# Storing the projection's parts in one DMA for both sides, pairing heads in columns, and loading two heads first from two queues

## The chip, the cores and the metric

The kernel runs as one program on the 8 cores of one Trainium2 chip. Each core works alone on half of one of four sequences' outputs (cores 2n and 2n + 1 share sequence n and both compute its first attention in full). The metric is the device time in microseconds of the slowest core.

## The reference, cut to what matters

The model is a chain of four residual blocks on x (4, 1024, 128): attention with 16 heads of 8 elements, a gated feed-forward, a second attention with 16 heads of 64 elements, and the feed-forward again. Only the first block is touched:

```python
qkv = (layernorm(x) @ w_qkv).reshape(B, L, 3, H, Dh)        # H = 16, Dh = 8
attn = softmax(q @ k.T * Dh ** -0.5 + phi_bias(L))
out = (attn @ v) @ w_proj + b_proj
x = x + out
```

## The kernel before, in words

`project_a` is the first projection. SP loads x in two halves and the weights. VectorE (DVE) normalizes each half (`variance`, `normalize`), TensorE (PE) turns it and multiplies by the q and k weights, and each of q and k ("side") is split into three bf16 parts whose sum is the fp32 value: part 0 by ScalarE (ACT), parts 1 and 2 from the rest, by ACT, DVE and GpSimd (POOL). In the tile `parts` a row is one element of one head, so a head's 8 elements are spread over 8 partitions, 16 apart. They go through DRAM to be regrouped: `store(part)` writes both sides of a part out, and `load_parts` reads them back into `aa_q` and `aa_k`, where 48 partitions (6 blocks of 8 elements) hold what one head needs for a product that is exact to three parts. Even heads lie in partitions 0 to 50, odd heads in 64 to 114. Meanwhile POOL clears the two tiles `aa_vst` (the second lies in `wb_big`) by a memset each, and ACT and DVE fill them with v (`weigh_values`, L193, and the loop at L251).

`load_parts` is called for two groups of heads. Group 0, heads 0 to `A_FIRST` - 1 = 3, is loaded at the end of `project_a`; group 1, heads 4 to 15, at the start of `attend_a`. Each call for a group makes 12 DMAs: 3 steps over the rows (8, 16 and 24 rows at a time, `A_RUNS`), 2 sides, even and odd heads. Between the two functions stand a barrier of all engines and the clearing of semaphores (`restart`).

`attend_a` works on 8 pairs of heads p. TensorE computes q k for 16 tiles of a pair (L1034, into `aa_psM`) and DVE takes each row's maximum (L930). These maxima are turned (L1063), copied (L947), and sent by two small DMAs into rows 48 to 50 of `aa_q`, from where the score product (L1027) subtracts them. ACT then takes the exponent (L912), and TensorE multiplies by v (L1091). The order on TensorE is written out by hand: 16 tiles of pair 0, 8 filler products (`keep_busy`, L1054), the turn, 3 tiles of pair 1, 8 fillers, and then pair 0's scores with the rest of pair 1's maxima between them. Pair 2's first tile comes in the middle of that (at kb = 6). Before the first tile of a pair, `free_for` waits until the pair's group has landed:

```python
if tile == 0:
    pe.wait_ge(loaded[2 * p // A_FIRST > 0], NLOAD)     # NLOAD = 12 * 16
```

With `A_FIRST = 4` heads, pairs 0 and 1 wait for group 0, and pairs 2 to 7 for group 1. SP sends out `prefetch` DMAs for later stages between those of the maxima.

## Time and profile before

| | |
|---|---|
| time, median of 3 runs | 623.0 us (622.47 to 623.84) |
| the profiled execution's own time | 623.83 us |
| its span on the slowest core, core 5 | 621.9 us |
| spans of the other cores | 618.4 to 620.4 us |
| TensorE busy / mean granted clock on core 5 | 528.5 us (85%) / 0.904 |
| first tile of pair 0, first exponent (core 5) | 30.01 us, 56.90 us |

The profile is of one execution. The 1.9 us between its time and its span lie outside what the trace covers. Times in rows are microseconds from the start of the span of the core shown (core 5 unless said otherwise). The bracket at a row's end is the idle time of the engine ahead of it and what ended it. Timeline rows merge neighbours of one line (x6 is six instructions in that stretch), and an issue row on SPq is the time the queue spent on issuing, not the transfer.

### The profile page before, as it was taken

How to read it: one execution, taken by the hardware profiler on the slowest of the kernel's cores; microseconds unless marked ns; L12 is line 12 of the kernel's file. 1: busy time of each engine (PE TensorE's matmuls, PEld its weight loads, DVE VectorE, ACT ScalarE, POOL GpSimd, SP SyncE). 2: the span in 40 equal slices, each digit the busy share in tenths (PEclk: the TensorE clock that was granted, in tenths of full speed). 3: DMA queues.
4: the chain of work that ended last, by engine and by line, in shares of the span. 5: the costliest groups of instructions: out<-in, count | busy, mean ns of one | idle time of the engine just before them, and what ended most of it. 6: DMA issues, size and time to landing. Idle time of an engine off the chain costs nothing. (4 is left out here: it accounts for less than half of the span.)

```text
span 621.9 us, 15742 instructions; the slowest of 8 cores (618.4 to 621.9 us)
## 1 busy us (share of the span) xinstructions
PE 528.5 (85%) x6254; PEld 323.4 (52%) x6254; DVE 466.1 (75%) x845; ACT 418.9 (67%) x823; POOL 293.5 (47%) x381
## 2 busy tenths in 40 slices
PE   3258998998998897686967999998979999999865
PEld 2102232332233233453435798897448788889844
DVE  4597889897898302674997799985997689896374
ACT  2502788796787881544774689899777388989551
POOL 4120554553555551350872466664772266656172
PEclk9655799997899997896996799999989699999997
DMA  4494201000000005602355100000255100000710
GB/s 117 153 136 115 107 7 38 2 2 3 2 1 8 3 1 189 218 2 40 62 107 103 19 4 4 3 4 18 50 107 111 19 4 3 3 6 4 227 45 18
DMA packets 28282, 32.02 MB, mean 51 GB/s; under 512 B 6317, under 2 KB 23863, under 8 KB 27455
## 3 DMA queue, kind: packets, MB, share of 16 engines
q1 hardware_dynamic: 28209, 31.01, 20.3%
q8 instruction: 51, 0.84, 0.5%
q14 instruction: 22, 0.18, 0.1%
HBM read 21.63 MB, written 1.84 MB: 38 GB/s over the span
## 5 line engine op out<-in xcount | busy, mean ns | idle before, releaser
L912 ACT ACTIVATE aa_prob<-aa_psS 128x512 f32<-128x512 f32 x256 | 139.6, 596 | 59.4 <-PE aa_psS L1027 57.6
L930 DVE TENSOR_REDUCE aa_mx<-aa_psM 128x2 f32<-128x1024 f32 x128 | 148.8, 1218 | 19.5 <-PE aa_psM L1034 18.6
L1781 ACT ACTIVATE tb_hi<-b_psS 128x512 f16<-128x512 f32 x144 | 87.9, 610 | 31.1 <-PE b_psS L1677 25.8
L1833 POOL TENSOR_TENSOR tb_lo<-tb_full,tb_hi 128x512 f16<-128x512 f32 x64 | 73.9, 1157 | 71.2 <-ACT tb_full L1781 70.6
L1338 DVE TENSOR_REDUCE tb_nm<-b_psM 128x1 f32<-128x512 f32 (+7 forms) x128 | 92.1, 752 | 12.0 <-PE b_psM L1315 10.5
L1034 PE MATMUL aa_psM<-aa_k,aa_q 48*128 48x512 bf16 x256 | 79.0, 439 | 23.7 <-DVE aa_mx L930 12.2
L870 POOL TENSOR_TENSOR aa_prob<-aa_prob,aa_near 128x256 f32<-128x256 f32 x64 | 46.7, 730 | 96.3 <-ACT aa_prob L912 96.2
L1676 PE MATMUL b_psS<-tb_qa,tb_ka 128*128 128x128 f16 x576 | 90.1, 223 | 2.3 <-DMA tb_qb<-tb_turned 0.6
L1677 PE MATMUL b_psS<-tb_qb,tb_kb 94*128 94x128 f16 x576 | 89.7, 223 | 0.0
L1781 ACT ACTIVATE tb_full<-b_psS 128x512 f32<-128x512 f32 x144 | 87.9, 611 | 0.0
L1027 PE MATMUL aa_psS<-aa_q,aa_k 51*128 51x512 bf16 x256 | 83.2, 404 | 3.5 <-DMA aa_q<-aa_mT 3.4
L1854 DVE TENSOR_TENSOR tb_lo<-tb_full,tb_hi 128x512 f16<-128x512 f32 x80 | 56.1, 701 | 17.6 <-ACT tb_full L1781 17.0
L1711 PE MATMUL b_psO<-tb_v,tb_hi 128*128 128x65 f16 x576 | 66.5, 194 | 0.9 <-POOL tb_lo L1833 0.9
L1713 PE MATMUL b_psO<-tb_v,tb_lo 128*128 128x65 f16 x576 | 66.7, 194 | 0.0
L1712 PE MATMUL b_psO<-tb_v,tb_hi 128*128 128x64 f16 x576 | 66.4, 192 | 0.0
L1676 PEld LDWEIGHTS b_psS<-tb_qa,tb_ka 128*128 128x128 f16 x576 | 56.0, 100 | 5.6 <-ACT tb_full L1781 3.4
L1677 PEld LDWEIGHTS b_psS<-tb_qb,tb_kb 94*128 94x128 f16 x576 | 57.4, 100 | 0.0
L1313 PE MATMUL b_psM<-tb_kc,tb_qb 91*128 91x512 f16 x192 | 53.9, 355 | 3.6 <-DVE tb_nm L1338 1.5
L1711 PEld LDWEIGHTS b_psO<-tb_v,tb_hi 128*128 128x128 f16 x576 | 54.2, 98 | 4.5 <-ACT tb_full L1781 1.0
L1712 PEld LDWEIGHTS b_psO<-tb_v,tb_hi 128*128 128x128 f16 x576 | 53.0, 98 | 0.8 <-issue 0.3
L1713 PEld LDWEIGHTS b_psO<-tb_v,tb_lo 128*128 128x128 f16 x576 | 53.0, 97 | 0.0
L1091 PE MATMUL aa_psO<-aa_prob,aa_vst 128*32 128x256 f32 (+1 forms) x576 | 43.8, 389 | 1.3 <-ACT aa_oT L901 1.3
(259 smaller groups left out, 1065.4 us busy)
## 6 DMA issues: line engine op xcount, KB each, us to landing
tw<-in_tw_dram SPq DMA_DIRECT2D x2, 2048.0 KB, 13.4
perm<-in_perm_dram SPq DMA_DIRECT2D x1, 2048.0 KB, 11.6
tb_kb<-tb_ka SPq DMA_DIRECT2D x8, 256.0 KB, 4.6
tb_ka<-tb_ka SPq DMA_DIRECT2D x8, 256.0 KB, 3.9
tb_qa<-in_tw_dram SPq DMA_DIRECT2D x1, 2048.0 KB, 9.9
tb_ka<-in_tw_dram SPq DMA_DIRECT2D x1, 2048.0 KB, 16.9
parts<-pa_parts SPq DMA_DIRECT2D x6, 256.0 KB, 2.5
tb_qb<-tb_qa SPq DMA_DIRECT2D x6, 256.0 KB, 3.4
```

The source lines that it names most:

```text
L912: nc.scalar.activation(prob[:, kb % 4, h, half * 512:half * 512 + 512], psS[(at * 4 + 2 * half + h) % 3][:], ACT.Exp).then_inc(exp_done, 1)
L930: v.tensor_reduce(mx[:, tile % 2, :, tile // 2], psM[which][:].rearrange("p (h q) -> p h q", h=2), AX.X, ALU.max, negate=True).then_inc(us ...
L1027: mm.matmul(psS[at % 3][:], head(k, rows[h], i * 2 + h, kb * P, (kb + 1) * P), head(q, rows[h], i * 2 + h, half * 512, half * 512 + 512), ...
L1034: return mm.matmul(psM[which][:, h * 512:h * 512 + 512], head(q, qk_rows[h], p * 2 + h, qb * P, (qb + 1) * P), head(k, qk_rows[h], p * 2 + ...
L1338: ins = v.tensor_reduce(nm[:, q:q + 1], M[:, col:col + (q + 1) * P], AX.X, ALU.max, negate=True)
L1676: m.matmul(out, row("ka", P, n, *keys), row("qa", P, n, *queries), start=True, stop=False)
L1677: ins = m.matmul(out, row("kb", B_ROWS, n, *keys), row("qb", B_ROWS, n, *queries), start=False, stop=(q != kb))
L1711: m.matmul(out, hi[:, r, cols], v1, start=False, stop=False, skip_group_check=True)
L1712: m.matmul(out[:, 0:DB], hi[:, r, cols], v2, start=False, stop=False, skip_group_check=True)
L1713: ins = m.matmul(out, lo[:, r, cols], v1, start=False, stop=(q == kb), skip_group_check=True)
L1781: a.activation(to[:, r, :], psS[(par + u) % 2][:], ACT.Exp).then_inc(s["exp_done"], 1)
L1833: p.tensor_tensor(lo[:, r, :], full[:, r, :], hi[:, r, :], ALU.subtract).then_inc(s["lo_pool"], 1)
```

## The change

Five things change.

1. `store(part)` issues one DMA of 128 x 2 x 1024 for both sides, where it issued two of 128 x 1024, so 3 stores in place of 6. Each `stored` semaphore is awaited at 16.
2. `aa_q` and `aa_k` hold 8 columns of 1024 (pairs) in place of 16 (heads): an even and an odd head share the column of their pair, in their different partitions. The heads of one load now lie side by side in a partition.
3. `A_FIRST` counts pairs and is 1. Group 0 is pair 0, and group 1 is pairs 1 to 7. Pair 1 so waits for group 1.
4. Of group 0's 12 loads SP issues the 6 for the even head, and ACT the 6 for the odd head, two ahead of each of its last three copies into `aa_vst`.
5. POOL's second memset (of the tile in `wb_big`) waits until x is normalized.

```diff
--- before.py
+++ after.py
@@ -43,7 +43,7 @@
 VG = DA + 1
 
 
-A_FIRST = 4
+A_FIRST = 1
 
 A_ODD = 64
 NLOAD = 12 * 16
@@ -57,17 +57,16 @@
                 "stored1 stored2").split()
 
 
-def load_parts(sp, t, d, group, part):
-
-    first, last = ((0, A_FIRST), (A_FIRST, HA))[group]
+def load_parts(engine, t, d, group, part, odds=(0, 1)):
+
+    pairs = (slice(0, A_FIRST), slice(A_FIRST, HA // 2))[group]
     at, count = A_RUNS[part]
     for side, n in enumerate(("aa_q", "aa_k")):
-        for odd in range(2):
+        for odd in odds:
             src = d["parts"][side, 3 - count:3] if side else d["parts"][side, 0:count]
-            src = src.rearrange("s (e h) q -> (s e) h q", e=DA)[:, first + odd:last:2, :]
+            src = src.rearrange("s (e j o) q -> (s e) o j q", e=DA, o=2)[:, odd, pairs, :]
             row = odd * A_ODD + at * DA
-            sp.dma_start(t[n][row:row + count * DA, first + odd:last:2, :], src)\
-              .then_inc(t["sems_a"][f"loaded{group}"], 16)
+            engine.dma_start(t[n][row:row + count * DA, pairs, :], src).then_inc(t["sems_a"][f"loaded{group}"], 16)
 
 
 def project_a(nc, t, d):
@@ -116,15 +115,14 @@
             consts = t["sems_a"]["consts"]
             for odd in range(2):
                 row = odd * A_ODD + A_M
-                sp.dma_start(t["aa_k"][row:row + 3, odd:HA:2, :], d["a_ones"].unsqueeze(1).broadcast_to([3, HA // 2, L]))\
+                sp.dma_start(t["aa_k"][row:row + 3], d["a_ones"].unsqueeze(1).broadcast_to([3, HA // 2, L]))\
                   .then_inc(consts, 16)
             for n, src in (("aa_near", "near"), ("identb", "identb"), ("aa_back", "a_back"), ("aa_pick", "a_pick")):
                 sp.dma_start(t[n][:], d[src]).then_inc(consts, 16)
 
             def store(part):
-                for side in range(2):
-                    sp.dma_start(d["parts"][side, 2 - part if side else part], parts[:, side, part])\
-                      .then_inc(s[f"stored{part}"], 16)
+                to = d["parts"].rearrange("a b p l -> p (a b) l")[:, part:6 - part:5 - 2 * part, :]
+                sp.dma_start(to, parts[:, :, part]).then_inc(s[f"stored{part}"], 16)
 
             sp.wait_ge(s["part1"], 4)
             store(0)
@@ -134,8 +132,8 @@
             sp.wait_ge(s["part3k"], 2)
             store(2)
             for part in range(3):
-                sp.wait_ge(s[f"stored{part}"], 32)
-                load_parts(sp, t, d, 0, part)
+                sp.wait_ge(s[f"stored{part}"], 16)
+                load_parts(sp, t, d, 0, part, (0,))
 
         @block.vector
         def _(dve):
@@ -215,8 +213,9 @@
         @block.gpsimd
         def _(pool):
             nc.gpsimd.memset(v_a[:, :, :, DA:VG], 1.0).then_inc(s["v_zeroed"], 1)
-            for eight in range(2):
-                nc.gpsimd.memset(t["aa_vst"][eight], 0.0).then_inc(s["v_zeroed"], 1)
+            nc.gpsimd.memset(t["aa_vst"][0], 0.0).then_inc(s["v_zeroed"], 1)
+            pool.wait_ge(s["xn_ready"], 2)
+            nc.gpsimd.memset(t["aa_vst"][1], 0.0).then_inc(s["v_zeroed"], 1)
             for j in range(2):
                 pool.wait_ge(s["part2"], 2 * j + 1)
                 nc.gpsimd.tensor_tensor(parts[:, 0, 2, cols(j)], rest[:, 0, cols(j)], parts[:, 0, 1, cols(j)],
@@ -248,6 +247,10 @@
             act.wait_ge(s["v_zeroed"], 3)
             for side in range(2):
                 for eight in range(2):
+                    if (side, eight) != (0, 0):
+                        part = 2 * side + eight - 1
+                        act.wait_ge(s[f"stored{part}"], 16)
+                        load_parts(a, t, d, 0, part, (1,))
                     a.activation(t["aa_vst"][eight][:, :, :, side, 2 * VG:3 * VG], v_a[:, :, eight * 8:eight * 8 + 8], ACT.Copy)
 
         @block.tensor
@@ -852,7 +855,7 @@
                 sp.wait_ge(use_done, use_of_turn(p)[0] + 1)
                 for h in range(2):
                     row = h * A_ODD + A_M
-                    to = q[row:row + 3, p * 2 + h, :].rearrange("r (i e) -> r i e", e=P)
+                    to = q[row:row + 3, p, :].rearrange("r (i e) -> r i e", e=P)
                     sp.dma_start(to, mT[h * 3 * NT:(h + 1) * 3 * NT, :]).then_inc(m_loaded, 16)
 
                 sp.wait_ge(m_loaded, 32 * p + 32)
@@ -1007,7 +1010,7 @@
             mm = nc.tensor
 
             def head(x, rows, n, a, b_):
-                return x[rows, n, a:b_]
+                return x[rows, n // 2, a:b_]
 
             rows = (slice(0, A_ROWS), slice(A_ODD, A_ODD + A_ROWS))
             qk_rows = (slice(0, A_QK), slice(A_ODD, A_ODD + A_QK))
@@ -1038,7 +1041,7 @@
             def free_for(p, tile, r):
 
                 if tile == 0:
-                    pe.wait_ge(loaded[2 * p // A_FIRST > 0], NLOAD)
+                    pe.wait_ge(loaded[p >= A_FIRST], NLOAD)
                 if r >= 2:
                     pe.wait_ge(use_done, r - 1)
 
@@ -2052,8 +2055,8 @@
                                (sb(c, "aa_vst", [P, 4096], F32)[:], big[:])]
                 t["aa_back"] = sb(c, "aa_back", [P, 512], F32)
                 t["aa_pick"] = sb(c, "aa_pick", [P, 4 * VG], F32)
-                t["aa_q"] = sb(c, "aa_q", [A_ODD + A_ROWS, HA, L], BF16)
-                t["aa_k"] = sb(c, "aa_k", [A_ODD + A_ROWS, HA, L], BF16)
+                t["aa_q"] = sb(c, "aa_q", [A_ODD + A_ROWS, HA // 2, L], BF16)
+                t["aa_k"] = sb(c, "aa_k", [A_ODD + A_ROWS, HA // 2, L], BF16)
                 t["aa_near"] = sb(c, "aa_near", [P, NT, P], F32)
                 t["null_raw"] = sb(c, "null_raw", [T_M, HB, DB + 1], F32)
                 t["null_split"] = sb(c, "null_split", [T_M, HB, DB + 1], F16)
```

On SP, the end of `project_a`, before. Here `pa_parts` is the tile and `parts` the DRAM tensor, and the shape is that of the destination.

```order
L126 DMA parts<-pa_parts 128x1024 [waits pa_part1]
L126 DMA parts<-pa_parts 128x1024
L126 DMA parts<-pa_parts 128x1024 [waits pa_part2]
L126 DMA parts<-pa_parts 128x1024
L126 DMA parts<-pa_parts 128x1024 [waits pa_part3k,pa_part3q]
L126 DMA parts<-pa_parts 128x1024
L69 DMA aa_q<-parts 8x2x1024 [waits pa_stored0]
```

The same place now:

```order
L125 DMA parts<-pa_parts 128x2x1024 [waits pa_part1]
L125 DMA parts<-pa_parts 128x2x1024 [waits pa_part2]
L125 DMA parts<-pa_parts 128x2x1024 [waits pa_part3k,pa_part3q]
L69 DMA aa_q<-parts 8x1024 [waits pa_stored0]
L69 DMA aa_k<-parts 8x1024
L69 DMA aa_q<-parts 16x1024 [waits pa_stored1]
L69 DMA aa_k<-parts 16x1024
```

Nine issues remain of 18, and each load carries one head for every row instead of two.

On ACT, the end of `project_a` before (the copy of v, then the four copies into the two v tiles), up to the function's end:

```order
L245 ACTIVATE pa_v<-pa_psV 128x128x8 [waits pa_v_ready]
L251 ACTIVATE aa_vst<-pa_v 128x64x9 [waits pa_v_zeroed,pa_v_copied]
L251 ACTIVATE wb_big<-pa_v 128x64x9
L251 ACTIVATE aa_vst<-pa_v 128x64x9
L251 ACTIVATE wb_big<-pa_v 128x64x9
```

and now:

```order
L244 ACTIVATE pa_v<-pa_psV 128x128x8 [waits pa_v_ready]
L254 ACTIVATE aa_vst<-pa_v 128x64x9 [waits pa_v_zeroed,pa_v_copied]
L69 DMA aa_q<-parts 8x1024 [waits pa_stored0]
L69 DMA aa_k<-parts 8x1024
L254 ACTIVATE wb_big<-pa_v 128x64x9
L69 DMA aa_q<-parts 16x1024 [waits pa_stored1]
L69 DMA aa_k<-parts 16x1024
L254 ACTIVATE aa_vst<-pa_v 128x64x9
L69 DMA aa_q<-parts 24x1024 [waits pa_stored2]
L69 DMA aa_k<-parts 24x1024
L254 ACTIVATE wb_big<-pa_v 128x64x9
```

Six loads and three waits for stores are put between the last four copies.

On PE, from the turn of pair 0's maxima on, before (L1034 is the maxima's product, here of pair 1; the row with `aa_m_loaded` is pair 0's first score):

```order
L1063 MATMUL aa_psM<-identb,aa_mparts 128x128 [waits aa_use_done,aa_m_split,aa_consts]
L1034 MATMUL aa_psM<-aa_k,aa_q 128x512 [waits aa_use_done,aa_loaded0]
L1034 MATMUL aa_psM<-aa_k,aa_q 128x512 [waits aa_use_done]
L1054 MATMUL aa_psS<-aa_k,aa_q 128x512 x8
L1027 MATMUL aa_psS<-aa_q,aa_k 128x512 [waits aa_m_loaded,aa_consts]
```

and now:

```order
L1066 MATMUL aa_psM<-identb,aa_mparts 128x128 [waits aa_use_done,aa_m_split,aa_consts]
L1037 MATMUL aa_psM<-aa_k,aa_q 128x512 [waits aa_use_done,aa_loaded1]
L1037 MATMUL aa_psM<-aa_k,aa_q 128x512 [waits aa_use_done]
L1057 MATMUL aa_psS<-aa_k,aa_q 128x512 x8
L1030 MATMUL aa_psS<-aa_q,aa_k 128x512 [waits aa_m_loaded,aa_consts]
```

The order is the same, but pair 1's first tile waits for `aa_loaded1`, which in the kernel before is first waited for by pair 2, in the middle of pair 0's scores. The loads of group 1 at the start of `attend_a` stand where they stood, with 7 heads for a row in place of 6.

## Rows read from the trace of the kernel before

**Rows 1.** Page: busy time by engine; clock and DMA, 40 slices.

```profile
PE 528.5 (85%) x6254; PEld 323.4 (52%) x6254; DVE 466.1 (75%) x845; ACT 418.9 (67%) x823; POOL 293.5 (47%) x381
...
PEclk9655799997899997896996799999989699999997
DMA  4494201000000005602355100000255100000710
```

**Rows 2.** Timeline, 4 to 10 us: start, duration, engine, line.

```profile
4.39 3.51 POOL L219 MEMSET wb_big<- 128x4096 f32 x1
...
4.68 0.87 DVE L153 BATCH_NORM_STATS2 pa_stats<-pa_x 128x6 f32<-128x128 f32 x4 [4.68 <-DMA pa_x<-in_x_sorted_dram]
...
6.00 1.93 DVE L158 TENSOR_SCALAR pa_var<-pa_mv 128x4 f32<-128x4 f32 x1
...
8.00 0.38 DVE L156 BATCH_NORM_AGGREGATE pa_mv<-pa_stats 128x2 f32<-128x6 f32 x4
...
8.70 1.11 DVE L165 TENSOR_SCALAR pa_xn<-pa_x,pa_mv,pa_rstd 128x128 f32<-128x128 f32 x4
```

**Rows 3.** Timeline of the SP queue, 18 to 37 us.

```profile
18.13 3.86 SPq L126 DMA_DIRECT2D parts<-pa_parts  x6
22.03 0.96 SPq L69 DMA_DIRECT2D aa_q<-parts  x2
...
26.76 0.89 SPq L69 DMA_DIRECT2D aa_k<-parts  x2
28.49 0.34 SPq L845 DMA_DIRECT2D null_diag<-in_b_diag_dram  x1
...
29.36 0.68 SPq L847 DMA_DIRECT2D null_raw<-in_null_v_dram  x1
30.08 1.34 SPq L69 DMA_DIRECT2D aa_q<-parts  x2
```

**Rows 4.** Line L126, the stores: issue to landing.

```profile
DMA to landing us min/median/max: 2.1/2.5/3.2
```

**Rows 5.** Timeline, projection: DVE parts and last ACT copies.

```profile
14.73 0.69 DVE L207 TENSOR_TENSOR perm<-pa_psq,pa_parts 128x512 f32<-128x512 f32 x1 [3.10 <-ACT pa_parts L237]
...
19.94 1.15 DVE L210 TENSOR_TENSOR pa_parts<-perm,pa_parts 128x512 bf16<-128x512 f32 x1 [0.70 <-ACT pa_parts L240]
20.94 0.69 ACT L251 ACTIVATE aa_vst<-pa_v 128x576 f32<-128x576 f32 x1
...
22.68 0.67 ACT L251 ACTIVATE wb_big<-pa_v 128x576 f32<-128x576 f32 x1
```

**Rows 6.** Timeline, start of the heads.

```profile
30.01 1.04 PE L1034 MATMUL aa_psM<-aa_k,aa_q 48*128 48x512 bf16 x4 [11.26 <-DMA aa_k<-parts]
...
30.74 18.19 DVE L930 TENSOR_REDUCE aa_mx<-aa_psM 128x2 f32<-128x1024 f32 x16 [2.04 <-PE aa_psM L1034]
...
50.67 0.29 PE L1063 MATMUL aa_psM<-identb,aa_mparts 128*128 128x128 bf16 x1
...
50.90 1.03 PE L1034 MATMUL aa_psM<-aa_k,aa_q 48*128 48x512 bf16 x4
...
56.90 0.60 ACT L912 ACTIVATE aa_prob<-aa_psS 128x512 f32<-128x512 f32 x1 [26.90 <-PE aa_psS L1027]
```

**Rows 7.** DMA packets of 30.9 to 33.1 us.

```profile
DMA packets 1505, 0.39 MB, mean 175 GB/s; under 512 B 1504, under 2 KB 1504, under 8 KB 1505
```

**Rows 8.** DMA packets of 33.1 to 51.6 us.

```profile
DMA packets 1339, 2.38 MB, mean 128 GB/s; under 512 B 187, under 2 KB 187, under 8 KB 1338
```

**Rows 9.** Stretches of core 5: engines, clock, DMA share, GB/s.

```profile
51.00:51.50 0.50, 0.50 (x4) 0.10 (x2) 0.22 (x1) 0.00 (x0) 0.00 (x0) 0.50 0.09 16
...
65.00:69.00 4.00, 4.00 (x32) 1.03 (x28) 2.45 (x2) 2.17 (x4) 0.71 (x2) 0.51 0.41 172
69.00:73.00 4.00, 4.00 (x48) 0.97 (x44) 3.62 (x4) 3.81 (x8) 3.50 (x3) 1.00 0.00 0
```

**Rows 10.** The same columns for core 2.

```profile
49.00:49.50 0.50, 0.50 (x3) 0.18 (x2) 0.43 (x3) 0.00 (x0) 0.00 (x0) 0.50 0.19 37
```

## The prediction

> **What bounds the kernel now.** I read the page first. TensorE is busy for 85% of the span, and the clock row and the DMA row show the one stretch where that is not so: the third and fourth slice (31 to 62 us), where the clock is at half (1.2 GHz) and the DMA engines are at nine tenths and then four [rows 1]. Everything that the change touches lies there or ahead of it, so I read the first 57 us by timelines and the rest not at all: what comes after moves as a block with the first score, except for the clock.
>
> The chain is this. The normalization on DVE, the products and the splitting into parts end with DVE's last part at 19.94 + 1.15 = 21.09 us [rows 5]. SP then issues the last stores and, back to back, the twelve loads of group 0, from 22.03 to 26.76 + 0.89 = 27.65 us, which is 0.47 us each [rows 3]. 0.84 us after that `attend_a` begins on SP (28.49), and 2.36 us after it TensorE, which had been idle for 11.26 us until a load landed, starts pair 0's first tile at 30.01 [rows 3, 6]. So SP's issuing is what the start waits for. The 16 tiles go at DVE's pace (18.19 us for 16), the fillers follow, TensorE turns the maxima at 50.67, starts pair 1's first tile at 50.90, and the first exponent comes at 56.90, that is 6.00 us after that tile [rows 6]. Pair 1's tile comes with no wait there: its data is in group 0, landed 20 us earlier. Group 1's data is still on the move at that very moment: packets of core 5 go on in the stretch 51.00 to 51.50 [rows 9]. Nobody waits for them now.
>
> **The change part by part.** All times are core 5's.
>
> *The memset.* DVE's small TENSOR_SCALAR (L158) begins at 6.00 and ends at 7.93, just behind POOL's memset (4.39 + 3.51 = 7.90), and the next DVE step follows at 8.00 [rows 2]. Without that lock the second half's statistics (0.87 us, as for the first half) start at about 6.15 and end at 7.05 in place of 7.95: gain 0.9 us. It is no more than 1.93 less about 0.2 = 1.7, and 0 if the second half of x comes late. By the Trainium skill ("SBUF — State Buffer", "Who interferes with whom") DVE in a two-port mode and GpSimd exclude each other for a whole instruction; the row agrees, with 1.93 us and an end 0.03 us after the memset's. The memset now runs from about 8.70 + 2.5 - 0.9 = 10.3 to 13.8 us, beside only small DVE work; DVE's next large step, the subtraction of 14.73, comes at 13.8 [rows 2, 5], so I cost its new place at nothing. If DVE were shut out for all of it and slightly past, it would be 0.2 us.
>
> *The stores.* Three issues in place of six. The last part is ready at 21.09 - 0.9 = 20.2 us. Its store of both sides lands at the latest 3.2 us on [rows 4], 23.4; the first two land well ahead of their loads. The number of bytes is the same.
>
> *The first loads on two queues.* There is no row of a DMA issued by ACT. I price it as SP's, 0.47 us [rows 3]; as bounds, nothing (the queue issues while the engine still copies) and that price in full between copies. ACT's copies begin at 20.94 - 0.9 = 20.0 [rows 5]. In full: copy to 20.7, two issues to 21.65, copy (0.67) to 22.3, issues to 23.25, copy to 23.9, issues to 24.85, copy to 25.5. At the lower bound the store's landing decides: 23.4, issues to 24.3, copy to 25.0. SP is done by 24.3. So `project_a` ends at 25.0 to 25.5, now bound by ACT, not SP, against 27.65: 2.15 to 2.65 earlier, and I take 2.4. The Trainium skill ("DMA: Bandwidth & Descriptors", "Issuing engines are not separate DMA queues") says that several issuing engines save only the sequencer's time, as all share 16 DMA engines. Here that time is just what the start waits for, so rule and sum agree on a gain, and on no more bandwidth.
>
> The first tile follows the last issue by 2.36 us as before: 24.85 + 2.36 = 27.2, 2.8 us earlier. If nothing else changed, all behind it would move by 2.8 us. The turn would come at 50.67 - 2.8 = 47.9 and pair 1's tile at 48.1.
>
> *The new wait.* Pair 1 now belongs to group 1, and its first tile waits for all twelve loads of pairs 1 to 7. What is queued behind it on TensorE is pair 0's scores, and behind those ACT, POOL and the values; DVE has nothing else either. So it matters when those loads land. Before, the null values' packets (1504 under 512 B) fill 30.9 to 33.1 [rows 7], and then group 1 (6 heads x 48 rows x 2 halves x 2 sides = 1152 packets of 2 KB, 2.36 MB) takes until 51.5: 18.4 us at 128 GB/s, although SP had issued it all by about 30.08 + 12 x 0.47 = 36 us, so the issue is not its limit [rows 3, 8, 9]. I cannot see what limits it, so I scale by packets: 7 heads in place of 6 is 1344 packets, 18.4 x 7 / 6 = 21.5 us. It starts 2.4 us earlier, at 30.7, so it ends at 52.2, and with some 0.3 us to the semaphore the tile starts at 52.5: **1.6 us later than the 50.90 of before**. The bounds: 18.4 us as before (the packets now lie side by side in a partition, which could help) gives 30.7 + 18.4 + 0.3 = 49.4, 1.5 us earlier; no limit at all gives the 2.8 us. On other cores the same loads were quicker: core 2's end at 49.5 [rows 10], 16.4 us, which becomes 19.1 and a tile at 50.1, 0.8 us earlier than core 5's now. The time is that of the slowest core, which in this execution is the one with the slow loads; in others it may not be.
>
> By the Trainium skill's fit ("DMA: Bandwidth & Descriptors", "Anatomy of one DMA", about 2 us plus bytes at 436 GB/s) group 1 would take some 8 us, and the wait would not exist. This trace does not agree: 2.38 MB took 18.5 us.
>
> *The clock.* TensorE is at half clock until 69 us. There four exponents pass in 4 us, and eight in the 4 us after [rows 9], so each microsecond by which the rise comes later, relative to the work, costs half a microsecond. TensorE now stands idle from 48.1 to 52.5 after its fillers, where it was busy through. If the rise moves with the work the cost is nothing; if it slips by 3 us more, 1.5 us. I take nothing and keep the bound.
>
> *The rest* (columns by pair, small changes in access patterns) changes no instruction's size.
>
> **Sum.** 0.9 (memset), 1.5 more up to the end of `project_a` (2.4 together), against 3.1 more of transfer and the loss of 20 us of slack: +1.6 us on core 5, with the bound of ACT's side +1.35, and -0.8 on a core with quick loads. I take +1.0, nearer to core 5 because it sets the time here. The profiled execution's own 623.83 would become 624.8; the median of 623.0 lies 0.8 below it and becomes **624.0 us**.
>
> **Rivals.**
> - *The wait replaces the gain* (the forecast): 622.2 to 625.2. For it: the packets on the move at 51.0 to 51.5 and the waits' order. Chance 0.5.
> - *The loads get quick enough*: one mechanism, the rate of group 1. If its 1344 packets pass in under 19.9 us on the slowest core, pair 1's tile comes before 50.9. At the 18.4 us of before the time is 623.0 - 1.5 = 621.5, at under 17.1 us the whole 2.8 comes through, 620.2. For it: packets side by side in the partition, and core 2's 16.4 us. Against: nothing in the row says that their place in the partition was the limit. Chance 0.27, of which 0.07 for the skill's rate, which gives 620.2.
> - *The clock slips too*, or ACT's issues are dearer than SP's (each 0.2 us more shifts the loads by 1.2 us in all): 624.6 + 1.0 to 1.5, so 625.6 to 626.1. For it: the new idle stretch just before the dense work. Chance 0.2.
> - *It does not do what it says*: the memset's lock was no loss and ACT ends where SP ended: loads end at 51.5 + 3.1, 3.7 us later, over 626.5. Chance 0.03.
>
> **How the numbers follow.** Range 620.4 to 626.1: it leaves out the ends of the quick and the dear case, under 2 in 10. The forecast's own range is 622.2 to 625.2. A measurement of this kernel tells 0.2%, 1.25 us, from no change, so faster means under 621.75 and slower over 624.25. The quick rival is nearly all faster (0.25). The forecast lies by 0.3 within and 0.2 above; the two dear ones are slower but for the edges (0.2). The rest, edges of the quick one and of the dear ones, is within: faster 0.25, same 0.36, slower 0.39.
>
> **What would show it.** The small TENSOR_SCALAR at 6 us takes 0.2 us and the normalization ends at about 10.3; `attend_a` starts at about 26.1; the first tile at about 27.2, released by a load; the maxima are turned at about 47.9; then TensorE waits for a DMA into `aa_q` or `aa_k` for about 4 us, longest on the cores with the slowest loads, and the last packets of group 1 fall at about 52. The prediction is wrong if that wait is short or missing, if group 1's packets do not take 7/6 of the time, or if `project_a` does not end near 25.2.

## The result: slower by 0.45%, and the profile after

The changed kernel took 626.4 us (median of 20 runs, 622.8 to 642.5), the kernel before 623.8 us (20 runs, 622.5 to 639.4). The ratio is 1.0045, 95% interval 1.0024 to 1.0065: **slower by 2.8 us**, 1.5 to 4.0. The forecast of 624.0 us against 623.0 was a ratio of 1.0016, with a range up to 626.1. So the sign was right and the size too small. 0.8 us of the gap is the yardstick: the three runs shown of before had a median 0.8 us below that of its twenty. In some executions cores of one die, or of both, have a lowered clock throughout; the ratios leave out those in which one die alone is slowed, and "undisturbed cores" below are those with a mean granted clock of 0.90 or more.

The profiled execution of the changed kernel took 627.72 us. I read its cores first: from the first to the last instruction, and the mean granted clock.

```profile
core 0: 621.4 us, clock 0.906
core 1: 619.0 us, clock 0.909
...
core 5: 625.9 us, clock 0.902
core 6: 619.3 us, clock 0.915
```

Core 1 is 0.5 us slower than before (618.5), core 5 is 4.0 us slower (621.9). The kernel's time is that of its slowest core, so the question is what sets core 5 apart. The page of core 5, busy time, clock and DMA in 40 slices, and the row of the maxima's product from the list of costly groups:

```profile
PE 528.9 (84%) x6254; PEld 325.5 (52%) x6254; DVE 465.4 (74%) x845; ACT 419.4 (67%) x823; POOL 294.3 (47%) x381
...
PEclk9655599999999998797896799999989699999997
DMA  4395200100000004602265100000256100000600
...
L1037 PE MATMUL aa_psM<-aa_k,aa_q 48*128 48x512 bf16 x256 | 77.7, 433 | 29.1 <-DMA aa_k<-parts 16.6
```

Work is as before [rows 1]. The maxima's product now stands idle for 16.6 us until a load lands: 8.97 ahead of pair 0's first tile and 7.64 ahead of pair 1's, as the next timelines show. The clock's fifth slice is at 5 in place of 7.

**From the normalization to the first tile.** Timeline of core 5, in the order of the prediction's steps (ACTq and SPq are the issues of DMAs by ACT and SP):

```profile
6.01 0.17 DVE L156 TENSOR_SCALAR pa_var<-pa_mv 128x4 f32<-128x4 f32 x1
...
7.68 0.60 DVE L163 TENSOR_SCALAR pa_xn<-pa_x,pa_mv,pa_rstd 128x128 f32<-128x128 f32 x2
...
13.09 0.60 ACT L236 ACTIVATE pa_parts<-pa_psq 128x512 bf16<-128x512 f32 x1 [1.11 <-PE pa_psq L273]
...
14.79 0.60 ACT L236 ACTIVATE pa_parts<-pa_psk 128x512 bf16<-128x512 f32 x1 [1.11 <-PE pa_psk L273]
...
17.78 3.41 SPq L125 DMA_DIRECT2D parts<-pa_parts  x3
...
20.59 0.69 ACT L254 ACTIVATE aa_vst<-pa_v 128x576 f32<-128x576 f32 x1
...
20.70 0.51 ACTq L69 DMA_DIRECT2D aa_q<-parts  x1
...
23.37 0.69 ACT L254 ACTIVATE aa_vst<-pa_v 128x576 f32<-128x576 f32 x1 [1.11 <-DMA parts<-pa_parts]
...
25.81 0.69 ACT L254 ACTIVATE wb_big<-pa_v 128x576 f32<-128x576 f32 x1 [1.74 <-DMA parts<-pa_parts]
...
27.10 0.32 SPq L848 DMA_DIRECT2D null_diag<-in_b_diag_dram  x1
...
27.52 1.04 PE L1037 MATMUL aa_psM<-aa_k,aa_q 48*128 48x512 bf16 x4 [8.97 <-DMA aa_k<-parts]
27.96 0.68 SPq L850 DMA_DIRECT2D null_raw<-in_null_v_dram  x1
```

The small TENSOR_SCALAR takes 0.17 us in place of 1.93, and the subtraction starts at 7.68 in place of 8.70 [rows 2]: 1.0 us. But the products' first results reach ACT 1.70 us apart, where before it was 1.04:

```profile
14.10 0.60 ACT L237 ACTIVATE pa_parts<-pa_psq 128x512 bf16<-128x512 f32 x1 [1.11 <-PE pa_psq L270]
15.14 0.60 ACT L237 ACTIVATE pa_parts<-pa_psk 128x512 bf16<-128x512 f32 x1 [0.44 <-PE pa_psk L270]
```

The k side's two products, before and now:

```profile
13.86 1.25 PE L270 MATMUL pa_psk<-pa_xnT,pa_w 128*128 128x512 f32 x2
```

```profile
12.84 1.92 PE L273 MATMUL pa_psk<-pa_xnT,pa_w 128*128 128x512 f32 x2
```

They start 1.0 us earlier but take 1.92 us in place of 1.25. Two such products take 1.91 us at the start of this stretch and 1.02 at its end, in both kernels, so I read it as TensorE at its lower clock for longer. The clock column itself gives 1.00 there and does not show it. The first store goes out at 17.78 in place of 18.13 [rows 3]: 0.35 us is left of the 1.0. ACT then waits twice, 1.11 and 1.74 us, for a store to land. The last copy ends at 26.50, `attend_a` begins at 27.10 and the first tile at 27.52, 2.5 us earlier than before [rows 6]. The null values are issued at 27.96, and their first packets run at 31.0, 3.0 us on; before it was 1.5 us (issue at 29.36, packets from 30.9) [rows 3, 7]. On the other seven cores it stays at 1.4 to 1.8 us now; what held these packets up on core 5 is not shown.

Core 5 is also the core on which the memset cost least before. There the small TENSOR_SCALAR took 2.2 to 3.1 us on the other seven; here core 2:

```profile
4.79 3.14 DVE L158 TENSOR_SCALAR pa_var<-pa_mv 128x4 f32<-128x4 f32 x1
```

On all eight it ended at 7.9, behind the memset, and x was normalized from 8.70 on, so the memset also held the cores in step. Now that step starts at 6.9 to 8.1 us. The first store comes at 15.8 to 18.1 (before 18.0 to 18.8), 1.2 us earlier in the mean, and pair 0's tile at 25.5 to 28.1 (before 29.8 to 30.4).

**From the turn to the first exponent.** PE, DVE and ACT of core 5:

```profile
48.18 0.29 PE L1066 MATMUL aa_psM<-identb,aa_mparts 128*128 128x128 bf16 x1
56.10 1.04 PE L1037 MATMUL aa_psM<-aa_k,aa_q 48*128 48x512 bf16 x4 [7.64 <-DMA aa_k<-parts]
...
56.75 3.49 DVE L933 TENSOR_REDUCE aa_mx<-aa_psM 128x2 f32<-128x1024 f32 x3 [8.03 <-PE aa_psM L1037]
...
62.10 0.60 ACT L915 ACTIVATE aa_prob<-aa_psS 128x512 f32<-128x512 f32 x1 [33.49 <-PE aa_psS L1030]
```

TensorE idles 7.64 us and DVE 8.03 us. The first exponent comes 6.00 us after pair 1's tile, as before, at 62.10 in place of 56.90 [rows 6]. On core 1 of the same execution the wait is 2.59 us and the tile comes at 49.09, before the 50.90 of the kernel before:

```profile
46.21 0.29 PE L1066 MATMUL aa_psM<-identb,aa_mparts 128*128 128x128 bf16 x1
49.09 1.04 PE L1037 MATMUL aa_psM<-aa_k,aa_q 48*128 48x512 bf16 x4 [2.59 <-DMA aa_k<-parts]
```

**The loads of group 1**, packets of core 5 from 34 us to their end, and the engines' stretches with clock, DMA share and GB/s as the last three columns:

```profile
DMA packets 1495, 2.67 MB, mean 123 GB/s; under 512 B 199, under 2 KB 199, under 8 KB 1495
```

```profile
40.00:50.00 10.00, 6.38 (x19) 1.58 (x17) 7.52 (x12) 0.00 (x0) 0.00 (x0) 0.50 0.82 125
50.00:56.00 6.00, 0.00 (x0) 0.00 (x0) 0.00 (x0) 0.00 (x0) 0.00 (x0) 0.50 0.50 108
```

It is the rate of before, 123 against 128 GB/s [rows 8], for 7/6 of the bytes. From the last packet of the null values to the last of group 1, the eight cores took 19.1 to 21.9 us, mean 20.3, and before 16.2 to 18.3, mean 17.3: a factor of 1.17, which is 7/6. The ends lie from 48.5 (core 1) to 55.5 us (core 5), before from 49.4 to 51.4.

### The profile page after: what moved, and what is told of

Its sections match the earlier page's. It is cut to its first block and busy times, and to the rows that moved or that the text cites. A ratio compares the mean times of both kernels' runs of the same rounds, so it can differ in the third digit from the quotient of the medians.

```text
span 625.9 us, 15739 instructions; the slowest of 8 cores (619.0 to 625.9 us)
## 1 busy us (share of the span) xinstructions
PE 528.9 (84%) x6254; PEld 325.5 (52%) x6254; DVE 465.4 (74%) x845; ACT 419.4 (67%) x823; POOL 294.3 (47%) x381
## 5 line engine op out<-in xcount | busy, mean ns | idle before, releaser
L1784 ACT ACTIVATE tb_hi<-b_psS 128x512 f16<-128x512 f32 x144 | 88.0, 611 | 31.7 <-PE b_psS L1680 26.3
L1037 PE MATMUL aa_psM<-aa_k,aa_q 48*128 48x512 bf16 x256 | 77.7, 433 | 29.1 <-DMA aa_k<-parts 16.6
L1030 PE MATMUL aa_psS<-aa_q,aa_k 51*128 51x512 bf16 x256 | 81.9, 399 | 4.7 <-DMA aa_q<-aa_mT 4.7
L1680 PEld LDWEIGHTS b_psS<-tb_qb,tb_kb 94*128 94x128 f16 x576 | 57.5, 100 | 0.0
L1316 PE MATMUL b_psM<-tb_kc,tb_qb 91*128 91x512 f16 x192 | 54.5, 360 | 3.5 <-DMA tb_kc<-tb_ka 1.4
```

What stands on the lines that cost most here:

```text
L1030: mm.matmul(psS[at % 3][:], head(k, rows[h], i * 2 + h, kb * P, (kb + 1) * P), head(q, rows[h], i * 2 + h, half * 512, half * 512 + 512), ...
L1037: return mm.matmul(psM[which][:, h * 512:h * 512 + 512], head(q, qk_rows[h], p * 2 + h, qb * P, (qb + 1) * P), head(k, qk_rows[h], p * 2 + ...
L1680: ins = m.matmul(out, row("kb", B_ROWS, n, *keys), row("qb", B_ROWS, n, *queries), start=False, stop=(q != kb))
L1784: a.activation(to[:, r, :], psS[(par + u) % 2][:], ACT.Exp).then_inc(s["exp_done"], 1)
```

## The experiments

Every kernel's first exponent is read on all eight cores, since all later work moves with it. The ratios of whole times have wide intervals here; beside each stands the median span of the undisturbed cores, n of them, with that of before in the same comparison. Such a median tells where most cores lie and not the slowest one: in the main comparison two of the latest cores, at 628.7 and 630.0 us, have a mean clock of 0.89 and so are left out of it.

| kernel | pair 0's tile, mean | wait ahead of pair 1's tile | first exponent, mean (range) | undisturbed cores, n | of before |
|---|---|---|---|---|---|
| before | 30.1 | none | 57.0 (56.7 to 57.3) | | |
| changed | 27.0 | 2.6 to 7.6 | 58.2 (55.1 to 62.1) | 620.5, 146 | |
| changed, 2nd | 26.6 | 3.3 to 5.0 | 57.5 (56.4 to 58.7) | 620.9, 22 | 620.6 |
| changed, 3rd | 26.3 | 2.9 to 5.5 | 57.4 (55.5 to 59.1) | 620.8, 39 | 619.0 |
| memset alone | 28.4 | none | 55.2 (54.6 to 56.1) | 618.5, 16 | 620.5 |
| pair 0 alone in group 0 | 29.3 | 3.2 to 5.5 | 60.4 (58.9 to 62.2) | 622.8, 16 | 620.5 |
| the same, 2nd | 29.1 | 3.7 to 6.0 | 60.8 (59.5 to 62.8) | 622.8, 57 | 619.0 |
| changed, two pairs first | 28.3 | none | 55.2 (53.6 to 56.3) | 618.3, 12 | 620.5 |
| the same, 2nd | 28.6 | none | 55.5 (54.3 to 56.3) | 618.2, 37 | 620.4 |
| changed, three groups | 26.7 | none | 54.5 (53.8 to 55.8) | 617.2, 32 | 620.4 |
| the same, 2nd | 26.6 | none | 54.5 (53.3 to 56.1) | 616.5, 34 | 619.0 |

The theory to be tested: the start gains about 3 us, pair 1's wait for group 1 takes it back and more, by as much as the loads are late on each core. The rivals: the merged stores or ACT's part in the issuing is the loss; or it is the clock alone.

### The memset alone

```diff
 # before
-            for eight in range(2):
-                nc.gpsimd.memset(t["aa_vst"][eight], 0.0).then_inc(s["v_zeroed"], 1)
+            nc.gpsimd.memset(t["aa_vst"][0], 0.0).then_inc(s["v_zeroed"], 1)
+            pool.wait_ge(s["xn_ready"], 2)
+            nc.gpsimd.memset(t["aa_vst"][1], 0.0).then_inc(s["v_zeroed"], 1)
```

> The kernel before with only POOL's second memset moved behind the normalization. The normalized second half was 1.0 us earlier in the changed kernel, but the first store only 0.35. Theory (TensorE's clock rises no earlier, so products at half clock eat most of it): 0.3 to 0.6 us faster, within noise of before. Rival (ACT and the stores ate it): 1 us faster, 622.0.

Measured: ratio 0.9957 (0.9843 to 1.0071), which says nothing; undisturbed cores 2.0 us shorter than before; first exponents 1.7 us earlier in the mean. That is more than the 0.3 to 0.6 us expected, which I had read from core 5, where the lock was shortest: over eight cores this edit alone brings the first store 1.6 us forward and 1.7 us of the 3.1 by which pair 0's tile comes earlier. It also opens the cores' spread: the first exponents lie 1.5 us apart, before 0.6.

### The wait alone

```diff
 # before
-A_FIRST = 4
+A_FIRST = 2
```

Pair 0 alone in group 0, with the layout, the stores and the queues of before; run twice.

> The kernel before with only pair 0 (2 heads) in the first group, nothing else changed; the loads keep their 12 issues. Theory (the wait costs it): TensorE waits for a DMA ahead of pair 1's first tile until 52 to 57 us, time 626 to 630, more than the changed kernel by the 1 to 2 us that its other parts gain. Rival (it is the other parts): within 0.2% of before, 623.

> Before with only pair 0 in the first group once more, for its time: 1.004 to 1.010 of before; it has the wait and none of the gains, so it is no faster than the changed kernel.

Measured: ratios 0.9954 (0.9854 to 1.0054) and 1.0014 (0.9930 to 1.0098), inconclusive; undisturbed cores 2.3 and 3.8 us longer than before. The trace shows the wait on all eight cores. Here core 1 of the first:

```profile
50.45 0.29 PE L1063 MATMUL aa_psM<-identb,aa_mparts 128*128 128x128 bf16 x1
56.23 1.03 PE L1034 MATMUL aa_psM<-aa_k,aa_q 48*128 48x512 bf16 x4 [5.49 <-DMA aa_k<-parts]
```

The group of seven heads costs 3.4 to 3.8 us at the first exponent without any other part of the change. The time of 626 to 630 us that I expected was not reached by the undisturbed cores (622.8); that they lie 1.9 to 2.3 us above those of the changed kernel fits the 1 to 2 us expected, at its upper end.

### The wait taken out of the changed kernel

Two ways: two pairs in the first group (`A_FIRST = 2` in the changed kernel), and three groups, of pair 0, pair 1, and the rest:

```diff
 # changed
-    pairs = (slice(0, A_FIRST), slice(A_FIRST, HA // 2))[group]
+    pairs = (slice(0, 1), slice(1, 2), slice(2, HA // 2))[group]
...
-            for part in range(3):
-                load_parts(sp, t, d, 1, part)
+            for group in (1, 2):
+                for part in range(3):
+                    load_parts(sp, t, d, group, part)
...
-                    pe.wait_ge(loaded[p >= A_FIRST], NLOAD)
+                    pe.wait_ge(loaded[min(p, 2)], NLOAD)
```

> The changed kernel with pairs 0 and 1 in the first group again, so that pair 1 no longer waits for the long loads. Theory (the wait for group 1 costs the time, everything else gains a little): no wait of TensorE for a DMA ahead of pair 1's first tile, first exponent 1.5 to 3 us earlier than in the kernel before, time 620.5 to 622.5, that is 0.998 or less of before, and runs as close together as those of before. Rival (the change's other parts cost it: ACT's issues, the stores, the layout): the time stays at 625 or above.

> The changed kernel with pairs 0 and 1 in the first group once more, for its time: its first exponents came 1.3 to 3.5 us earlier than before in the first look, so 1 to 2 us under before in time; three groups at most 1 us better still.

> The changed kernel with three groups: pair 0, pair 1, pairs 2 to 7. Pair 1's tile waits for twelve short loads of 192 packets, which pass in about 3 us behind the null values, that is by about 36 us. Theory (the wait for the long loads is the whole loss): no wait ahead of pair 1's first tile, which comes at about 48, and a first exponent at about 54, 2 to 3 us earlier than before; time about 2 us under the kernel before on the same chip, 4 to 5 under the changed one, where the chip lets it be told. Rival (the rest of the change costs it): the time stays above before.

> Three groups once more, for a time on a chip at a quiet clock. Theory (the wait is the whole loss): 0.994 to 0.997 of before, that is 619 to 621, where the changed kernel is 626. Rival (the late tail comes from other parts): above 0.998.

Measured: two pairs first, ratios 0.9939 (0.9785 to 1.0094) and 0.9976 (0.9918 to 1.0034), undisturbed cores 2.2 us shorter than before, both times. Three groups, ratios 0.9973 (0.9935 to 1.0012) and 0.9817 (0.9701 to 0.9933), undisturbed cores 3.2 and 2.5 us shorter. The second ratio is far from what its cores show and rests on few runs; I trust the cores. In its profiled execution the spans of the cores were 614.3 to 619.0 us, before 618.4 to 621.9. By its cores this is 0.4 to 0.5% faster than before, **the best of the versions here** together with its variant with the stores apart (below). By ratios of whole times a gain is not settled. PE and SP of core 5 in that execution:

```profile
47.60 0.29 PE L1067 MATMUL aa_psM<-identb,aa_mparts 128*128 128x128 bf16 x1
47.82 1.04 PE L1038 MATMUL aa_psM<-aa_k,aa_q 48*128 48x512 bf16 x4
...
55.45 0.58 PE L1031 MATMUL aa_psS<-aa_q,aa_k 51*128 51x512 bf16 x1 [1.68 <-DMA aa_q<-aa_mT]
```

```profile
48.17 1.65 SPq L860 DMA_DIRECT2D aa_q<-aa_mT  x2
```

Pair 1's tile follows the turn at once. What is late next is the maxima's transfer: 12 KB, issued from 48.17 on, on a queue that had been idle for 9 us, and the score that needs it starts at 55.45. So of 3.1 us at pair 1's tile only 0.8 us reach the first exponent on this core; in the mean it is 2.5 of 3.5. And although no core waits for group 2 here, the first exponents lie 2.0 and 2.7 us apart in the two profiles, so part of the scatter comes with the earlier start and not with the wait for the long loads.

### The maxima's transfer issued by ACT

Three groups, and pair 0's two maxima DMAs issued by ACT instead of SP:

```diff
 # three groups
+        def send_maxima(engine, p):
+            engine.wait_ge(use_done, use_of_turn(p)[0] + 1)
...
+                if p > 0:
+                    send_maxima(sp, p)
...
+            send_maxima(nc.scalar, 0)
```

> Three groups, with pair 0's maxima sent to their rows by ACT's queue, which is empty, in place of SP's, which still has group 2's loads before them. With three groups the first exponent came 6.0 to 8.0 us after pair 1's first tile, where 6.0 is the work alone. Theory (those two small DMAs stand behind the loads on the same queue): 6.0 us on all cores and 0.5 to 1 us off the median core. Rival (the DMA engines are full, whatever the queue): 6 to 8 us as before.

```profile
48.09 1.64 ACTq L848 DMA_DIRECT2D aa_q<-aa_mT  x2
```

```profile
54.78 0.58 PE L1036 MATMUL aa_psS<-aa_q,aa_k 51*128 51x512 bf16 x1 [1.08 <-DMA aa_q<-aa_mT]
```

Measured (ACT's issue, and PE's first score, core 5): still 6.7 us from issue to score; first exponent 54.5 in the mean, unchanged; ratio 0.9923 (0.9854 to 0.9993), undisturbed cores 617.9 (n = 26) against 620.6. Another queue does not help. The packets of core 5 by queue (q1 is SP's, q10 ACT's) show why, from 48.1 to 53.4 us, where the loads' packets run, and from 53.4 to 54 us:

```profile
q1 hardware_dynamic: 439, 0.82, 71.8%
```

```profile
q10 hardware_dynamic: 54, 0.01, 13.5%
q1 hardware_dynamic: 5, 0.00, 2.5%
```

Up to 53.4 us not one packet of the maxima passes; the loads' last one ends at 53.6. On all eight cores their last packet ends 3.5 to 5.8 us after the issue and within 0.3 us of the loads' last one. Where the loads had ended by then (memset alone, two pairs first) it ends 2.4 to 2.5 us after the issue.

### Parts of the early start

Three groups with one part undone: a store for each side, or all first loads on SP.

```diff
 # three groups, stores apart (each wait for a store is at 32 again)
-                sp.dma_start(to, parts[:, :, part]).then_inc(s[f"stored{part}"], 16)
+                for side in range(2):
+                    sp.dma_start(d["parts"][side, 2 - part if side else part], parts[:, side, part])\
+                      .then_inc(s[f"stored{part}"], 16)
 # three groups, SP alone
-                load_parts(sp, t, d, 0, part, (0,))
+                load_parts(sp, t, d, 0, part)
...
-                    if (side, eight) != (0, 0):
-                        part = 2 * side + eight - 1
-                        act.wait_ge(s[f"stored{part}"], 16)
-                        load_parts(a, t, d, 0, part, (1,))
```

> Three groups, with a store for each side again. The one store for both sides landed later than I had put it (its loads waited 1 to 2 us on ACT). If merging gains by SP's issue time: pair 0's first tile comes 0.3 to 0.8 us later than with three groups (26.0 to 27.1). If SP's issue time does not matter any more, since the stores' landing decides: within 0.2 us of it.

> Three groups, with all twelve first loads issued by SP. If the issuing is what the first tile waits for: six more issues of 0.47 us less the wait for the last store, first tile 1 to 2 us later than with three groups. If the landing of the last store decides: the four loads behind it cost two issues more, 0.9 us.

Measured: ratios 0.9954 (0.9865 to 1.0043) and 0.9937 (0.9870 to 1.0005); undisturbed cores 617.4 (n = 32) and 618.4 (n = 34), before 620.6. By the traces: stores apart, pair 0's tile at 26.5 in the mean against 26.7, so merging gained nothing; SP alone, 28.4, 1.65 us later, and the first exponent 56.4, 2.0 later. So 1.7 us of the early start are the memset's and 1.4 to 1.7 the second engine's. The first rival falls: neither part is a loss.

### What limits the loads

Four kernels. Group 1's odd rows issued by ACT (two queues); the columns ordered so that a row's seven heads lie side by side in DRAM (packets of 14 KB in place of 2 KB); the null values' transfer behind group 1; and three groups with eight transfers of 256 KB ahead of groups 1 and 2, which wait for them. These last read the same tensor `parts` in 1024 packets of 2 KB but write 128 partitions; nothing uses the data, so the kernel's time means nothing.

```diff
 # changed, two queues
-                load_parts(sp, t, d, 1, part)
+                load_parts(sp, t, d, 1, part, (0,))
...
+            for part in range(3):
+                load_parts(nc.scalar, t, d, 1, part, (1,))
 # changed, side by side
-            src = src.rearrange("s (e j o) q -> (s e) o j q", e=DA, o=2)[:, odd, pairs, :]
+            src = src.rearrange("s (e o j) q -> (s e) o j q", e=DA, o=2)[:, odd, pairs, :]
...
-    qk = w[:, :2 * D].reshape(D, 2, HA, DA).transpose(0, 1, 3, 2)
+    qk = w[:, :2 * D].reshape(D, 2, HA // 2, 2, DA).transpose(0, 1, 4, 3, 2)
 # three groups, spread
+            for n in range(NT):
+                src = d["parts"].rearrange("a b p l -> p (a b) l")[:, n % 6, :]
+                sp.dma_start(spread[:, n, :], src).then_inc(t["sems_a"]["spread"], 16)
+            sp.wait_ge(t["sems_a"]["spread"], 16 * NT)
```

> The changed kernel with the odd heads' loads of group 1 issued by ACT, even ones by SP. If what limits group 1 is that each DMA is confined to a few partitions and the next DMA of the one queue stands behind it, even and odd partitions now move side by side and the transfer shortens from 18 to 24 us to 12 to 16, the wait ahead of pair 1 shrinks to 0 or 1 us, time 620 to 622.5. If it is a bandwidth that both share (DRAM side, or the engines themselves), the transfer keeps its length and the time is that of the changed kernel, 626.

> The changed kernel with the columns of the q and k weights in the order element, odd, pair, so that the seven heads that a row of group 1's loads fetches lie side by side in DRAM too: each row is one run of 14 KB on both sides, not seven of 2 KB. If the 0.2 us and more that a packet of 2 KB takes there is a cost per packet or comes from the reads' stride, the same bytes pass at twice the rate or more, the wait ahead of pair 1 is gone, and the time is 620 to 622 on a quiet chip. If it is the writes into a few partitions, or the engines' rate for these, the transfer keeps its 18 to 22 us, whatever the packets' size.

> The changed kernel with the null values' load (1536 pieces of 256 B, 2.2 to 3 us of the DMA engines) issued behind group 1's loads. The wait ahead of pair 1 shortens by what the null values took, 2 to 3 us, if the transfers simply queue; POOL has until about 57 us for what it makes of the null values, so nothing else moves.

> Three groups, with 8 DMAs of 128 rows of 2 KB (the same DRAM tensor, packets of 2 KB as in the loads, 2 MB in all) sent into a tile of all 128 partitions ahead of the loads of groups 1 and 2, which wait for them; nothing is left out. If the slowness of the loads (0.15 to 0.3 us for a packet of 2 KB) comes from writing into few partitions with few engines, these 1024 packets pass at 300 GB/s or more, in 6 to 7 us, and the loads behind them again at 110 to 150. If it comes from reading this tensor, they take 16 us at 130 GB/s.

Measured. Two queues: ratio 1.0025 (0.9934 to 1.0115), wait 5.5 to 8.0 us, first exponent 60.6 in the mean, undisturbed cores 623.8 (n = 11) against 620.5: later by 2.4 to 3.1 us than the changed kernel, and not level with it as the second theory had it. Side by side: 1.0021 (0.9993 to 1.0049), wait 2.7 to 6.1, 58.1, cores 621.3 (n = 35) against 620.4. Null values last: one profile and no time to compare, wait 3.2 to 4.8, first exponent 57.4, no better than the changed kernel itself (57.4 to 58.2), where 2 to 3 us had been expected. Packets of core 5 from 33 to 50 us, first with two queues, then side by side:

```profile
DMA packets 2091, 2.05 MB, mean 121 GB/s; under 512 B 1230, under 2 KB 1230, under 8 KB 2091
```

```profile
DMA packets 283, 2.10 MB, mean 123 GB/s; under 512 B 137, under 2 KB 137, under 8 KB 137
```

A seventh of the data packets, and the rate stays at 121 to 123 GB/s. And the spread kernel's core 5, first the eight transfers to 128 partitions (31 to 37 us), then the loads (47 to 56 us):

```profile
31.00:37.00 6.00, 3.38 (x12) 0.52 (x10) 6.00 (x6) 0.00 (x0) 3.19 (x2) 0.50 0.87 261
...
47.00:56.00 9.00, 5.42 (x16) 1.48 (x15) 3.70 (x4) 0.00 (x0) 0.00 (x0) 0.50 0.91 133
```

With the same source tensor, the same queue and packets of the same size, and the DMA engines at about nine tenths in both, 128 partitions take 261 GB/s (all 1024 packets in 8.7 us, where 6 to 7 had been expected) and the loads of 8, 16 and 24 rows take 133. So neither reading 2 KB pieces of `parts` nor issuing on one queue limits the rate to that of the loads; the transfers differ in their number of rows, which is that of the partitions written. Whether it is the partitions, how a load of few rows is dealt to the engines, or the order in which rows of `parts` are read, these runs do not separate. That part stays open.

### The changed kernel again

> The changed kernel itself, beside the kernel before, for the spans of all its cores. Theory (pair 1 waits for a transfer whose end is scattered from core to core, and the time is the slowest core's): the median core within 0.5 us of before's, the upper tenth of the cores 2 to 3 us above before's, and first exponents spread over 5 us or more where before spreads over 1. Rival (all cores lose alike): the median core is 2.5 us or more above before's.

> The changed kernel itself beside before, for spans of cores at a quiet clock: the median core within 1 us of before, the slowest core of an execution 2 to 3 us above before's, time 1.0045 of before as measured.

Measured: the second, ratio 1.0112 (1.0053 to 1.0171), higher than the 1.0045 but of the same sign; the third gave no ratio, with 636.2 us (626.1 to 645.5) against 635.2 of before. The latest of the eight first exponents is 58.7 and 59.1 us, against 62.1 in the first profile and 57.3 before. So the first profile's core 5 is the far end of a scatter, not the rule. Two expectations missed: the first exponents lie 2.3 and 3.6 us apart and not 5 or more, and the upper tenth of the undisturbed cores begins at 623.1 and 623.4 us against 623.1 and 622.0 of before, not 2 to 3 us above it (but that measure leaves out the latest cores).

## Why the prediction missed, step by step

The mechanism was the forecast one: pair 1's tile waits for group 1, and the wait takes back more than the start gains. The step that failed is the price of that wait on the slowest core, the +1.0 of the sum: it measured +2.8 (1.5 to 4.0).

**The memset: right for core 5, and read from the core that showed least.** 0.17 us in place of 1.93, gain 1.0 where 0.9 was said; over the eight cores the normalization starts 0.7 to 1.8 us earlier. By the Trainium skill ("SBUF — State Buffer", "Who interferes with whom") DVE in a two-port mode and GpSimd shut each other out for a whole instruction; the trace agrees, with 1.9 to 3.1 us on the eight cores before and 0.17 in both kernels with the moved memset. The step to the stores failed on this core, where 0.35 us came through; the mean of the cores is 1.2 us, and with the memset alone 1.6.

**The stores: missed.** I bounded their landing by 3.2 us. The three of core 5 took 2.9, 2.9 and 4.1 us, and ACT waited for two of them. `project_a` ended at 26.5, not at 25.0 to 25.5.

**The first loads on two queues: right.** ACT's issues took 0.28 to 0.51 us (I priced 0.47), and the second engine is worth 1.65 us. `attend_a` at 27.10 where 26.1 was said, the first tile at 27.52 for 27.2, the turn at 48.18 for 47.9.

**The new wait: right in kind, and this is the step that failed in size.** It stands where it was put, released by a load into `aa_k`, and the factor of 7/6 holds on the mean of the cores (1.17 in this profile, 1.13 and 1.14 in the other two). But the tile came at 56.1 where 52.5 was said. Of these 3.6 us, 1.0 is the later start of `attend_a`, 1.5 that the null values' packets began 3.0 us after their issue in place of 1.5, 0.8 the two transfers' length (24.5 us from first to last packet for 23.7), 0.3 the rest. By the Trainium skill's fit for one DMA on the gpsimd path ("DMA: Bandwidth & Descriptors", "Anatomy of one DMA") an estimate for the group taken as one transfer is 8 us. The trace does not agree: it took some 20.

**The slowest core: the term that was mis-sized.** I took +1.0 from one core of one execution and a fast one beside it. What counts is the latest of eight. Before, the first exponents lie within 0.6 us: the memset's end lines the cores up, and no core waits for group 1, whose end at 49.4 to 51.5 us is far ahead of pair 2's first tile (74.2 on core 5). Now they lie 7.0, 2.3 and 3.6 us apart in the three profiles, and the latest is 4.8, 1.4 and 1.8 us later than before, while the mean is 1.3, 0.5 and 0.5 later. Over 19 of the 20 executions of the main comparison (all but that of 642.5 us) the median core's span has a median of 620.7 us (before 620.0, in its profile) and the slowest core's one of 624.4 (621.9). It was core 5 in six of them (in one level with core 2) and core 1 in four. By these two medians 0.7 us of 2.5 is a shift of all cores, and 1.8 is scatter, of group 1's end, which had been hidden behind some 20 us of slack, and of the start, which the memset had held together. Since before's side is one execution, and its undisturbed cores were shorter than the changed kernel's by 0.3 us in one later comparison and by 1.8 in the other, the split is not settled, and neither is how much of the scatter belongs to which source.

**The clock: taken at nothing, and it cost on core 5.** The stretches of core 5 before and after (the clock is the third column from the end):

```profile
140.00:156.00 16.00, 14.40 (x133) 3.73 (x133) 12.32 (x12) 11.04 (x21) 6.14 (x11) 0.79 0.01 3
...
68.00:76.00 8.00, 8.00 (x94) 2.19 (x90) 7.36 (x8) 7.00 (x14) 5.44 (x6) 0.94 0.01 3
```

```profile
140.00:156.00 16.00, 14.51 (x163) 4.23 (x162) 14.49 (x17) 13.16 (x25) 7.95 (x13) 1.00 0.02 4
...
68.00:76.00 8.00, 8.00 (x53) 1.71 (x52) 5.71 (x5) 4.54 (x9) 3.12 (x3) 0.50 0.00 0
```

The rise comes at 76.3 in place of about 69, 2 us more than the first exponent's delay of 5.2. Pair 1's maxima are sent at 84.28 in place of 78.09, so 1.0 us has been lost on top of the 5.2. But before, the clock fell again at 144 us (0.79 in that stretch), and now it stays at full there; core 5 ends 4.0 us later, so some 2 us come back behind 84 us. How much of them this stretch gives is not shown, as the clock's later falls differ too. The rival of the clock was real on this core and does not decide the sign.

**The rivals.** *Loads quick enough* fell: no core of the changed kernel's three profiles passed without a wait of at least 2.6 us, and the latest core's tile came at 56.1, 52.7 and 53.1 us. *The wait replaces the gain* holds, dearer than its own range. ACT's issues were not dearer than SP's, and *It does not do what it says* fell, with pair 0's tile 2.5 us earlier on core 5 and 3.1 in the mean. I saw, and wrote, that the slowest core need not be the same in each execution, and gave it no term.

## What to carry to other kernels

When a load is split so that the first consumer starts sooner, ask who now waits for the rest, and price that wait at the latest core's landing, not at one core's: scatter that slack had hidden comes through when the slack goes. A lock that costs time can also hold the cores in step, so without it they differ more. A third group for the second consumer keeps the early start without the wait. A long memset beside small DVE instructions on the first chain is worth moving by itself.

## What the runs showed of the hardware

- Loads from DRAM to 8 to 24 partitions ran at some 120 to 150 GB/s for 20 us, whatever the queue and the packet size; transfers to 128 partitions from the same tensor ran at 261 GB/s.
- A transfer of 12 KB issued on core 5 while such loads were on the move had its consumer start 6.7 to 7.3 us after the issue, from an idle queue of either engine. Its packets ended within 0.4 us of the loads' last ones, 3.5 to 6.3 us after the issue over the cores of three profiles, and 2.4 to 2.5 us after it where the loads had ended.
- One store of two sides landed in 2.9 to 4.1 us on core 5 where two of one side each took 2.1 to 3.2 [rows 4], and with the stores apart the first tile came no later, so merging them saved issues and no time.
- On eight cores a TENSOR_SCALAR of 0.17 us beside a GpSimd memset ended with the memset, after 1.9 to 3.1 us.
- An issue of a DMA by ACT took 0.28 to 0.51 us.
